# Expert rows at fixed places, 2,048 for each expert, and a table of each tile's first row

## The edit

Each expert gets 2,048 rows of its own in `expert_rows`, so an expert's first slot is a constant, 2048e, and 65,536 rows and 256 spare ones are blanked. The slots by which the results are gathered stay as they were; VectorE now makes them from the new ones by subtracting what each expert's rows were moved by. VectorE also makes a table, `tile_row`, with each tile's first row (clamped to the spare rows for tiles that nobody needs), TensorE transposes it, and SyncE loads the rows' addresses from it into registers.

```diff
...
 STEPS = -(-(MAX_TILES + LAG) // UNROLL) * UNROLL
+SPARE = E * T
 ZROWS = 4
...
-        self.xs, self.ys = dram("expert_rows", [(STEPS + 2) * XT, QD], F32), dram("expert_out", [STEPS * XT, QD], F32)
+        self.xs, self.ys = dram("expert_rows", [SPARE + XT, QD], F32), dram("expert_out", [STEPS * XT, QD], F32)
         with ExitStack() as ctx:
...
             self.tile_expert = sb(ctx, "tile_expert", [1, P], I32)
+            self.tile_row = sb(ctx, "tile_row", [1, P], I32)
...
-                blank = self.xs.rearrange("(n p k) d -> n p (k d)", p=P, k=ZROWS)
+                blank = self.xs[0:SPARE].rearrange("(n p k) d -> n p (k d)", p=P, k=ZROWS)
+                spare = self.xs[SPARE:].rearrange("(p k) d -> p (k d)", p=P)
                 sp.wait_ge(zeroed, len(zeros))
-                for n in range(blank.shape[0]):
-                    sp.dma_start(blank[n], zero[:, :]).then_inc(cleared, 16)
-                sp.wait_ge(cleared, 16 * blank.shape[0])
+                with sp.Fori(0, blank.shape[0] // 8) as it:
+                    for k in range(8):
+                        sp.dma_start(blank[bass.ds(it * 8 + k, 1)].rearrange("n p d -> (n p) d"), zero[:, :]).then_inc(cleared, 16)
+                sp.dma_start(spare, zero[:, 0:XT // P * QD]).then_inc(cleared, 16)
+                sp.wait_ge(cleared, 16 * (blank.shape[0] + 1))
...
         full = sb(mem, "rt_full", [P, T // XT], F32)
-        tiles_e, last_e, base_e, past = (sb(mem, f"rt_{n}", [P, E], F32) for n in ("tiles_e", "last_e", "base_e", "past"))
+        tiles_e, last_e, base_e, past, skipped, moved = (sb(mem, f"rt_{n}", [P, E], F32) for n in ("tiles_e", "last_e", "base_e", "past", "skipped", "moved"))
+        tile_row = sb(mem, "rt_tile_row", [P, 1], F32)
         ss, ve, sd, r2, tmp = (sb(mem, f"rt_{n}", [P, NT], F32) for n in ("ss", "ve", "sd", "r2", "tmp"))
...
         GW, LG = ps[:, 5, 0:C * E], ps[:, 6, 0:NE]
-        RANK, COUNT, TILE = ps[:, 4, 0:NE], ps[:, 5, 0:NE], ps[:, 7, 0:P]
-
-
-        STEP_CHOSEN, STEP_SLOT, STEP_TILES = 13, 26, 41
+        RANK, COUNT, TILE, ROW = ps[:, 4, 0:NE], ps[:, 5, 0:NE], ps[:, 7, 0:P], ps[:, 7, P:2 * P]
+
+
+        STEP_CHOSEN, STEP_SLOT, STEP_TILES = 13, 25, 46
...
                     nc.gpsimd.memset(full[:, n:n + 1], float(n * XT)).then_inc(const, 1)
+                for e in range(E):
+                    nc.gpsimd.memset(base_e[:, e:e + 1], float(e * T)).then_inc(const, 1)
                 for n, (b, c) in enumerate(order):
...
-                dve.wait_ge(const, 5 + T // XT)
+                dve.wait_ge(const, 5 + T // XT + E)
...
                 then(v.tensor_tensor_scan(last_e[:, :], keep[:, 0, :], tiles_e[:, :], 0.0, ALU.mult, ALU.add))
-                then(v.tensor_tensor(base_e[:, :], last_e[:, :], tiles_e[:, :], ALU.subtract))
-                then(v.tensor_scalar(base_e[:, :], base_e[:, :], float(XT), None, ALU.mult))
+                then(v.tensor_scalar(skipped[:, :], tiles_e[:, :], -float(XT), float(T), ALU.mult, ALU.add))
...
                 then(v.tensor_reduce(tile_of[:, :], past[:, :], AX.X, ALU.add))
+                then(v.tensor_tensor(moved[:, :], last_e[:, :], tiles_e[:, :], ALU.subtract))
+                then(v.scalar_tensor_tensor(moved[:, :], moved[:, :], float(XT), base_e[:, :], ALU.mult, ALU.subtract))
                 then(v.tensor_scalar(tile_of[:, :], tile_of[:, :], float(E - 1), None, ALU.min))
+                then(v.tensor_tensor(past[:, :], past[:, :], skipped[:, :], ALU.mult))
+                then(v.tensor_reduce(tile_row[:, :], past[:, :], AX.X, ALU.add))
+                then(v.tensor_scalar(past[:, 0:1], tile_number[:, :], float(XT), None, ALU.mult))
+                then(v.tensor_tensor(tile_row[:, :], tile_row[:, :], past[:, 0:1], ALU.add))
                 assert count[0] == STEP_TILES
...
                     choose(k)
+                    then(v.tensor_tensor(row[:, :, :].rearrange("p e t -> p t e"), a2[:, :, :], moved[:, :].unsqueeze(1).to_broadcast([P, NT, E]), ALU.mult))
+                    then(v.tensor_reduce(c3[:, :], row[:, :, :].rearrange("p e t -> p t e"), AX.X, ALU.add))
+                    then(v.tensor_tensor(self.slot[:, :, k], self.slot[:, :, k], c3[:, :], ALU.add))
                     then(v.tensor_tensor(a2[:, :, :], a2[:, :, :], cw[:, :, :], ALU.mult))
                     then(v.tensor_reduce(self.weight[:, :, k], a2[:, :, :], AX.X, ALU.add))
-                dve.wait_ge(tile_ps, 1)
+                dve.wait_ge(tile_ps, 2)
                 then(v.tensor_copy(self.tile_expert[:, :], TILE[0:1, :]))
+                then(v.tensor_scalar(self.tile_row[:, 0:P - 1], ROW[0:1, 1:P], float(SPARE), None, ALU.min))
...
-                pe.wait_ge(const, 5 + T // XT)
+                pe.wait_ge(const, 5 + T // XT + E)
                 pe.wait_ge(rounded, 2)
...
                 nc.tensor.transpose(TILE, tile_of[:, 0:1].to_broadcast([P, P]), ident[:, :]).then_inc(tile_ps, 1)
+                nc.tensor.transpose(ROW, tile_row[:, 0:1].to_broadcast([P, P]), ident[:, :]).then_inc(tile_ps, 1)
...
             def _(sp):
-                by_tile = self.xs.rearrange("(n h p) d -> n p h d", p=P, h=XH)
+                def at_row(rows_of, first):
+                    return rows_of[bass.ds(first, XT), :].rearrange("(h p) d -> p h d", p=P)
+
                 out = self.ys.rearrange("(n h p) d -> n p h d", p=P, h=XH)
-                for v in range(V):
+
+                def first_rows(at, n):
+                    _, found = nc.values_load_multi_w_load_instructions(
+                        self.tile_row[0:1, bass.ds(at, n)], engines=[mybir.EngineType.SP], min_val=0, max_val=SPARE,
+                        skip_runtime_bounds_check_because="a tile's first row, and clamped to the spare ones on the chip")
+                    return found
+
+                for v, first in enumerate(first_rows(0, V)):
                     y_out[v].start(sp)
-                    sp.dma_start(rows[:, v, :, :], by_tile[v]).then_inc(row_in[v].sem, 16)
+                    sp.dma_start(rows[:, v, :, :], at_row(self.xs, first)).then_inc(row_in[v].sem, 16)
                 with sp.Fori(0, STEPS // U) as it:
+                    first = first_rows(it * U + V, U)
                     for u in range(U):
...
                         sp.wait_ge(*x_ps.now(it, u + 1))
-                        sp.dma_start(rows[:, v, :, :], by_tile[bass.ds(it * U + (V + u), 1)].rearrange("n p h d -> p (n h) d")).then_inc(row_in[v].sem, 16)
+                        sp.dma_start(rows[:, v, :, :], at_row(self.xs, first[u])).then_inc(row_in[v].sem, 16)
                         sp.wait_ge(*y_done.now(it, u + 1))
```

## The program it belongs to

```python
resid2 = x
xn = rmsnorm(x, ln2_w)
xf = xn.reshape(T, H).astype(jnp.float32)
probs = jax.nn.softmax(xf @ gate_w.T, axis=-1)
_, sel = jax.lax.top_k(probs + bias_e, K)
rw = jnp.take_along_axis(probs, sel, axis=-1)
rw = rw / jnp.maximum(jnp.sum(rw, axis=-1, keepdims=True), NORM_MIN)
cw = jnp.zeros((T, E), jnp.float32).at[jnp.arange(T)[:, None], sel].set(rw)
g = jnp.einsum('th,ehi->tei', xf, weg)
u = jnp.einsum('th,ehi->tei', xf, weu)
hmid = jax.nn.silu(g) * u * cw[:, :, None]
moe_y = jnp.einsum('tei,eih->th', hmid, wed).reshape(B, S, H)
shared = jax.nn.silu(xn @ wsg) * (xn @ wsu) @ wsd
return resid2 + moe_y + shared
```

## The kernel as it stood

| | |
|---|---|
| time, median of two runs | 1540.28 us (1539.3 to 1541.27) |
| span of the profiled execution | 1540.5 us |
| TensorE matmul busy | 1343.5 us, 87% |
| VectorE busy | 1097.1 us, 71% |
| ScalarE busy | 811.0 us, 53% |
| GpSimd busy | 688.3 us, 45% |
| moved by DMA | 119.12 MB, mean 77 GB/s |
| `expert_rows<-gqa_zero`, 35 issues of 512 KB | 6.4 us from issue to landing |
| `ex_rows<-expert_rows`, 70 issues of 256 KB | 2.7 us from issue to landing |

### One profiled run, no edit

One profiled execution on the slowest core, in us unless ns is written; L12 is line 12 of the kernel. 1 busy time (PEld: TensorE's weight loads), 2 busy tenths in 40 slices (PEclk: granted clock), 3 DMA queues, 4 the chain that ended last, 5 costly groups with the idle time before them and its releaser, 6 DMA issues. The chain is left out here.

```text
span 1540.5 us, 26455 instructions
## 1 busy us (share of the span) xinstructions
PE 1343.5 (87%) x7853; PEld 1170.8 (76%) x7853; DVE 1097.1 (71%) x2321; ACT 811.0 (53%) x1883; POOL 688.3 (45%) x737
## 2 busy tenths in 40 slices
PE   3899989998999899975235999979999999999996
PEld 3788868887888688863125999968888888888885
DVE  7688777886877688736524888878667776677665
ACT  3677666766766677634003778843334334333431
POOL 2455545554555455512775555566412322232221
PEclk8999999999999899997577999979999999999998
DMA  5200000000650000009323666663010111101003
GB/s 172 70 15 1 3 22 15 1 2 23 272 221 1 2 1 2 1 17 307 106 102 118 199 202 203 201 191 89 28 48 27 51 32 50 48 27 54 27 20 120
DMA packets 85572, 119.12 MB, mean 77 GB/s; under 512 B 7744, under 2 KB 67168, under 8 KB 85344
## 3 DMA queue, kind: packets, MB, share of 16 engines
q1 hardware_dynamic: 75872, 93.66, 19.1%
q0 software_dynamic: 7152, 22.03, 4.4%
q10 hardware_dynamic: 2448, 2.23, 0.4%
HBM read 64.80 MB, written 53.08 MB: 77 GB/s over the span
## 5 line engine op out<-in xcount | busy, mean ns | idle before, releaser
L933 POOL TENSOR_TENSOR gqa_prob<-gqa_prob,gqa_rinv 128x128 f32<-128x128 f32 (+3 forms) x260 | 213.6, 851 | 201.5 <-DVE gqa_rinv L1120 201.5
L459 POOL TENSOR_TENSOR lin_qn<-lin_q,lin_rn 128x512 f32<-128x512 f32 x64 | 75.4, 1179 | 300.4 <-DVE lin_rn L609 282.8
L985 ACT ACTIVATE gqa_prob<-ps,gqa_nmax 128x128 f32<-128x128 f32 (+3 forms) x260 | 133.8, 527 | 75.5 <-DVE gqa_nmax L1091 75.4
L926 POOL TENSOR_TENSOR gqa_t<-gqa_swap,sinr 128x512 f32<-128x512 f32 x80 | 104.6, 1308 | 110.9 <-ACT gqa_swap L972 110.9
L1091 DVE CUSTOM_DVE_ANT_0 ps<-ps,mask 128x128 f32<-128x128 f32 (+3 forms) x260 | 119.3, 516 | 8.4 <-PE ps L110 6.6
L108 PE MATMUL ps<-gqa_k_hi,gqa_q_hi 128*128 128x128 f32 (+3 forms) x260 | 89.9, 346 | 31.1 <-DVE gqa_q_lo L1114 14.5
L108 PE MATMUL ps<-lin_w_hi,lin_xT_hi 128*128 128x512 f32 x256 | 107.3, 419 | 7.9 <-DVE lin_w_lo L595 7.9
L1130 DVE TENSOR_TENSOR gqa_pT_lo<-ps,gqa_pT_hi 128x512 fp32r<-128x512 f32 (+1 forms) x198 | 105.8, 586 | 0.0
L109 PE MATMUL ps<-lin_w_lo,lin_xT_hi 128*128 128x512 f32 x256 | 104.2, 407 | 0.0
L110 PE MATMUL ps<-lin_w_hi,lin_xT_lo 128*128 128x512 f32 x256 | 103.6, 405 | 0.0
L601 DVE TENSOR_TENSOR lin_qk<-lin_q,lin_ksum 128x512 f32<-128x512 f32 x64 | 73.9, 1154 | 37.0 <-ACT lin_ksum L555 36.2
(11 more groups left out here) (319 smaller groups left out, 4578.2 us busy)
## 6 DMA issues: line engine op xcount, KB each, us to landing
expert_rows<-gqa_zero SPq DMA_DIRECT2D x35, 512.0 KB, 6.4
ex_rows<-expert_rows SPq DMA_DIRECT2D x70, 256.0 KB, 2.7
expert_out<-ex_y SPq DMA_DIRECT2D x68, 256.0 KB, 2.2
wd<-in_wed SPq DMA_DIRECT2D x4, 1024.0 KB, 10.6
moe_rows<-moe_sum ACTq DMA_DIRECT2D x17, 128.0 KB, 1.7
x<-in_x SPq DMA_DIRECT2D x4, 512.0 KB, 6.6
xn_rows<-xf SPq DMA_DIRECT2D x4, 512.0 KB, 2.9
gqa_raw<-in_wq SPq DMA_DIRECT2D x4, 512.0 KB, 4.5
```

The lines of the kernel that those rows point to most:

```text
L459: nc.gpsimd.tensor_tensor(qn[:, t, :].rearrange(each, h=GH), q[:, t, :].rearrange(each, h=GH), rn[:, t, :].unsqueeze(2).to_broadcast([P, G ...
L926: nc.gpsimd.tensor_tensor(t2[:, r % 2, :], swap[:, r % 2, :], sinr[:, batch * S:(batch + 1) * S], ALU.mult).then_inc(t2_done.sem, 1)
L933: last = nc.gpsimd.tensor_tensor(at, at, rinv[:, n % 2, i:i + 1].to_broadcast([P, (i + 1) * P]), ALU.mult)
L985: nc.scalar.activation(prob[:, n % 2, off[i]:off[i + 1]], score(n, i), ACT.Exp, bias=nmax[:, n % 2, i:i + 1], scale=-1.0, accum_out=rsum[: ...
```

## Forecast, written ahead of the run

The prediction saw three stages with different limits: blanking hidden beside the grouped attention, VectorE lengthening the router, SyncE's loads delaying the experts' rows. It summed 8 + 1 + 2, 11 us over 1540.3, to 1551 us, range 1546 to 1560.

## On the chip

The kernel now needs 1.5% more time.

The kernel with the change takes 1564.41 us (two runs, 1563.34 and 1565.48), the kernel before 1540.28 us. The ratio is 1.0148, 95% interval 1.0115 to 1.018: slower, by 24 us, where 11 had been forecast and 20 was the far end of the range.

The account below looks back on a forecast made before the run.

Parts of the forecast that it names:

- the forecast's term for the register loads in the loop: Experts' loop: four SyncE loads ahead of every fourth tile's row transfer cost 0 to 0.3 us in 17 rounds, about 2 us.
- The router's block: Router: added VectorE work of 9.5 to 11 us, less 2.3 in hand, starts the shared expert's scatters 7 to 9 us later.
- the translation: Router, VectorE: a strided multiply, a reduction and a small add in each of four rounds, 8 to 9.5 us.
- the time in hand: Router's end: GpSimd's sixteenth scatter sets the end of the block, leaving VectorE 2.3 us before added work delays it.
- The first load of all: Ahead of the experts' first row transfer: two SyncE register loads, estimated at 1 us, once.
- The blanking: SyncE's writes beside the grouped attention: 128 of 512 KB and one small one, about 160 us, should cost nothing.
- it ends long before anybody waits for it: Writes beside the grouped attention end near 558 us, over 120 us before anybody waits for them.
- The strongest way to the other side: Router and experts' loop: extra VectorE work hides behind the scatters, the loop hides its loads, 1541 us; no separate chance given.

## Looking back

### Why the prediction missed

The kernel became 24 us slower, 1540.28 to 1564.41 us. The forecast was 1551, between 1546 and 1560: the right direction, and a size too small by more than half.

**The main cause is SyncE's register loads in the experts' loop, 15.6 of the 23 us between the two profiles.** At the start of each of 17 rounds SyncE loads four row numbers from SBUF before it may ask for the next tile's rows. The distance from the store ahead of it to that transfer went from 0.92 to 2.33 us, TensorE waited for rows 16 times (16.3 us in all, against one wait of 0.6 before), and the stretch from the first row transfer to the linear attention grew from 186.7 to 202.3 us. With nothing changed but the place of those loads, behind the last row transfer of a round, where SyncE stood idle anyway, the stretch was 186.3 us and the ratio to the kernel before fell from 1.0148 to 1.0048, 15.4 us of 1540. With the table alone put into the kernel before, rows and blanking untouched, the stretch grew by 18.7 us. So the loop's loss is the loads and where they stand, not the scattered rows or the larger tensor.

**The step that failed is the forecast's term for the register loads in the loop, "0 to 0.3 us in 17 rounds, about 2 us"; it measured 0.92 us a round, 15.6 us.** Two readings went into it. The price was taken from ScalarE, which stood idle for 0.6 us a round for five such loads. But ScalarE's load takes 0.57 us (0.70 in the kernel after) and SyncE's, of four values, 1.28: a price read on one engine was used for another. And that TensorE waited for rows only once was read as room for the loads without being measured. Since 1.41 us of delay cost 0.92 us a round and 1.00 us of delay (two values in place of four) 0.55, the room was about 0.45 us; with the table alone in the kernel before, 1.40 us of delay cost 1.10, which leaves 0.3. It could have been read ahead of time: in the kernel before, the rows at a round's start were asked for at 883.96 us and landed 2.7 us later, and TensorE took them up at 887.18, with 0.5 us in hand.

The Trainium skill, "DMA: Bandwidth & Descriptors", section "Latency and other measured facts", gives a floor of about 600 ns for a `tensor_load`. These traces differ, and they decide: GpSimd's loads took 0.52 us and ScalarE's 0.57 (medians, kernel before), and one of SyncE's, of two values in the loop's first round, 0.50. By 0.6 us, less the room of 0.45, the estimate for the loop would have been 2.6 us (17 times 0.15), hardly more than was forecast: SyncE's loads in the later rounds, 0.86 to 1.28 us, are dearer.

**The router's block: forecast 7 to 9 us later, measured 6.4.** The mechanism was right: VectorE's added operations end the block in place of GpSimd's scatters. Counted from the block's start, VectorE ended 10.6 us later (9.5 to 11 forecast). Of this the translation, a strided multiply, a reduction (1.0 us each) and a small add, is 9.2 us in four rounds. The forecast put it at 8 to 9.5 us, but its own prices, four times 0.69 to 1.02 twice and 0.2, add up to 6.3 to 9.0: that its total held is partly luck. What was mis-sized is the time in hand, 4.2 us and not 2.3: the next block begins 2.37 us after GpSimd's last scatter, but only 0.49 us after VectorE's last result, and 10.6 less 4.2 is the 6.4 measured. With the twelve operations cut to four small ones, the block took 68.0 us in place of 76.4, and the ratio to the kernel before was 1.0106 in place of 1.0148.

**The first load of all: forecast 1 us, measured 1.0**, from 67.91 to 68.93 us in the shared expert's stretch. Over all the kernels this stretch is 68.3 to 68.9 us with such a load and 67.5 to 67.9 without; the load itself, of two values, took 0.68 us. The forecast gave no row for its figure.

**The blanking: forecast nothing; the runs point to some 2 us.** The step "it ends long before anybody waits for it" was right: 128 transfers went out in 163.5 us, 1.28 us each, up to 563 us, 124 us ahead of the router. But it is not all: from the first of them to the router's first transfer it was 288.9 us, with 288.6 before, while four other kernels with the small blanking took 286.1 to 286.5 us there and three with the large one 287.7 to 289.5. With the large blanking still under way at 503 us, a pause in which TensorE and ScalarE wait for nothing that the profile shows was 2.6 to 4.4 us long on the one and 3.3 to 3.5 on the other, against 1.9 to 2.2 without it. No run changed the blanking alone, and what the engines waited for in that pause is not shown. The Trainium skill, "SBUF — State Buffer", section "Who interferes with whom", says that DMA and engines do not slow each other in SBUF. No run here tests that rule by itself: 405 GB/s moved beside the grouped attention, and the pause is the difference that its traces show.

The parts add up: the loads' place 15.4 us (1.0148 less 1.0048), the slots' translation 6.5 us (1.0148 less 1.0106), the first load 1.0 us make 22.9 us, of a difference that is 22.8 us by the ratio. That they meet so closely is luck, since each of these ratios is sure only to 3 to 5 us, and the blanking's part is not in the sum. By the stretches of the two profiles the same parts are 15.6, 6.4 and 1.0 of 23.0 us.

**The strongest way to the other side**, the extra VectorE work hidden behind the scatters, did not come: the sixteen scatters took 22.8 us in place of 22.4, and GpSimd waited 9.2 us at the block's end.

### What to carry to other kernels

In these traces a load of registers from SBUF held up what its engine did next, the row transfer by 1.41 us: what matters is what stands behind it. Put it where that engine waits anyway, one round ahead if need be, and read its price from that engine's own rows, since a load of five values cost 0.57 us on ScalarE and one of four 1.28 on SyncE. Before something is put ahead of a prefetch, take from the timeline when the transfer is asked for, when it lands and when it is needed; a missing wait says that there is room, not how much. Here it was 0.5 us. And compare a stretch over all the kernels at hand: for the blanking, a difference of 0.3 us between two traces hid one of some 2 us between two groups.

### What the runs showed of the hardware

- SyncE's load of four values into registers took 1.28 us where it followed a store, in the change and in the kernel before with the table, and 0.87 to 0.90 us where it followed a row transfer (once 1.11); of two values, 0.88 and 0.50 us. So two values more cost 0.4 us in either place, and the place behind a store 0.4 us. GpSimd's four values took 0.52 us. What sets SyncE's time apart from the others', and by its place, was not tried.
- ScalarE's load of five values took 0.56 to 0.57 us (medians) in the kernel before and in the two without a working load on SyncE, and 0.70 to 0.71 in the five where SyncE reads the table. VectorE's stayed at 0.59. No cause was tried.
- While 512 KB writes filled the DMA queues at 405 GB/s, one pause of TensorE and ScalarE without a wait that the profile shows was 0.4 to 2.5 us longer than without them, in three kernels against five.
- A block that ends with GpSimd's indirect transfers hands over 2.37 us after the last of them, one that ends with VectorE 0.49 us after its result.
- In both kernels whose text loads values on SyncE that nothing uses, the trace has no such load: an experiment that adds a cost must use what it adds, and the trace has to be searched for it before its time is read.
- The indirect transfers' issue on GpSimd, 0.96 us mostly, stretched to 1.46 us twice in the router's block after. Both began within 0.1 us of the start of VectorE's multiply of two SBUF tensors, the one that both kernels have. In the kernel before two beside it took 1.33 us, and in the kernel without the translation none did. The Trainium skill, "SBUF — State Buffer", section "Who interferes with whom", says that a VectorE instruction with two SBUF inputs contends with a GpSimd instruction that reads SBUF; that this is what happened here was not isolated.
